# Order of the preparation in a split-float32 Strassen-Winograd LoRA kernel: loads of W, first work of TensorE, order of x's sums and low parts

## The edit

The slots are loaded first, then all four quarters of W, and x's first blocks after them (before: x's blocks stood between the second and third quarter). TensorE runs 18 matmuls of the identity with itself, as soon as the identity is set, into a bank that is written anew later. GpSimd interleaves the sums and low parts of the first pair of x in the order in which the products use them (before: four sums, then six low parts). VectorE turns the two tiles of the first pair much later, with a low part of W between them, and ScalarE's high parts of x and A move accordingly. The windows are unchanged.

```diff
--- before.py
+++ after.py
@@ -55,6 +55,8 @@
     C = OH // P
     BANK = 512
     CONSTANTS = 9
+    IDENT_SET = 2
+    WARM_UP = 18
     PEELED = 2
     assert PER == 2 and RR == Q and OH == BANK and (PAIRS - 2 * PEELED) % 2 == 0
 
@@ -283,12 +285,12 @@
                 if exists(p + 2):
                     load_A(p + 2, slots_of(p + 2))
 
+            sp.dma_start(slots[:, :], slots_dram).then_inc(slots_loaded, 16)
             load_W(B11)
             load_W(B12)
-            load_x_blocks(0)
-            sp.dma_start(slots[:, :], slots_dram).then_inc(slots_loaded, 16)
             load_W(B22)
             load_W(B21)
+            load_x_blocks(0)
             sp.wait_ge(slots_loaded, 16)
             of = slots_of(0)
             load_A(0, of)
@@ -339,19 +341,38 @@
             assert done[0] == CONSTANTS
 
 
-            pool.wait_ge(constants_set, CONSTANTS)
-            pool.wait_ge(x_turned_done, 2)
-            for i, (to, a, b, op) in enumerate(x_sums()):
+            def first_sum(i):
                 if i > 0:
                     pool.wait_ge(x_sum_done, i)
-                pool.tensor_tensor(to, a, b, op).then_inc(x_sum_done, 1)
-            pool.wait_ge(x_sum_done, 4)
-            for i in (A11_B11, S1_T1, A12_B21, A22_T4, S2_T2, S4_B22):
+                to, left, right, op = x_sums()[i]
+                pool.tensor_tensor(to, left, right, op).then_inc(x_sum_done, 1)
+
+            def first_x_low(i):
                 if i > 0:
                     pool.wait_ge(x_lo_done, i)
                 pool.wait_ge(x_hi_done, i + 1)
                 pool.tensor_tensor(x_lo[:, i], x_source(i), x_hi[:, i].bitcast(F32), ALU.subtract
                                    ).then_inc(x_lo_done, 1)
+
+            pool.wait_ge(constants_set, CONSTANTS)
+            pool.wait_ge(x_turned_done, 2)
+            first_sum(S1)
+            pool.wait_ge(x_sum_done, 1)
+            first_x_low(A11_B11)
+            pool.wait_ge(x_lo_done, 1)
+            first_x_low(S1_T1)
+            pool.wait_ge(x_lo_done, 2)
+            first_x_low(A12_B21)
+            pool.wait_ge(x_lo_done, 3)
+            first_sum(S3)
+            pool.wait_ge(x_sum_done, 2)
+            first_x_low(A22_T4)
+            pool.wait_ge(x_lo_done, 4)
+            first_sum(S2)
+            first_sum(S4)
+            pool.wait_ge(x_sum_done, 4)
+            first_x_low(S2_T2)
+            first_x_low(S4_B22)
             for p in range(LAST):
                 for n in range(2):
                     add_x_and_store(p, n)
@@ -443,27 +464,29 @@
             nc.scalar.activation(B_split[BIAS, 0], B_raw[BIAS, 0], ACT.Copy).then_inc(bias_done, 1)
             W_high(S1_T1, 0)
             W_high(S1_T1, 1)
-            for i in (A11_B11, S1_T1, A12_B21, A22_T4):
-                x_high(i, 0)
             W_high(S4_B22, 0)
             W_high(S4_B22, 1)
             W_high(A12_B21, 0)
             W_high(S2_T2, 0)
             W_high(A12_B21, 1)
             W_high(S2_T2, 1)
+            W_high(S3_T3, 0)
+            W_high(A22_T4, 0)
+            x_high(A11_B11, 0)
             A_high(0)
+            W_high(S3_T3, 1)
+            x_high(S1_T1, 0)
+            x_high(A12_B21, 0)
+            W_high(A22_T4, 1)
+            x_high(A22_T4, 0)
             x_high(S2_T2, 0)
             x_high(S4_B22, 0)
-            W_high(S3_T3, 0)
-            W_high(A22_T4, 0)
-            W_high(S3_T3, 1)
-            W_high(A22_T4, 1)
             windows(act, window)
     
         @block.vector
         def _(dve):
-            def turn_x(p):
-                for n in range(2):
+            def turn_x(p, tiles=range(2)):
+                for n in tiles:
                     dve.wait_ge(x_blk_loaded[n], (p + 1) * (16 * NQ))
                     if reused(p):
                         dve.wait_ge(x_hi_done, p * PRODUCTS)
@@ -630,7 +653,6 @@
             W_low(A11_B11, 1)
             W_low(S1_T1, 0)
             W_low(S1_T1, 1)
-            turn_x(0)
             dve.wait_ge(bias_done, 1)
             nc.vector.scalar_tensor_tensor(B_split[BIAS, 1], B_split[BIAS, 0].bitcast(F32), bias_part[BIAS, 0:1],
                                            B_raw[BIAS, 0], ALU.mult, ALU.add).then_inc(bias_done, 1)
@@ -642,11 +664,13 @@
             W_low(A12_B21, 0)
             W_low(S2_T2, 0)
             W_low(A12_B21, 1)
+            W_low(S2_T2, 1)
+            turn_x(0, [0])
+            W_low(S3_T3, 0)
+            turn_x(0, [1])
             A_difference(0)
-            W_low(S2_T2, 1)
+            W_low(A22_T4, 0)
             A_low(0)
-            W_low(S3_T3, 0)
-            W_low(A22_T4, 0)
             W_low(S3_T3, 1)
             W_low(A22_T4, 1)
             dve.wait_ge(x_sum_done, 4)
@@ -783,13 +807,17 @@
 
                 pe.wait_ge(W_lo_done, AT[i, h] + 1)
 
-            pe.wait_ge(constants_set, CONSTANTS)
+
+            pe.wait_ge(constants_set, IDENT_SET)
+            for _ in range(WARM_UP):
+                pe.matmul(acc[:, 7, 0:P], ident[:, :], ident[:, :], start=True, stop=True)
             for h in range(2):
                 turn_W(B11, A11_B11, h).then_inc(W_set, 1)
             for h in range(2):
                 turn_W(B12, S1_T1, h)
                 split(A11_B11, h)
                 if h == 0:
+                    pe.wait_ge(constants_set, CONSTANTS)
                     pe.wait_ge(minus_done, 1)
                 take_off(S1_T1, A11_B11, h).then_inc(W_set, 1)
             for h in range(2):
```

## The computation

```python
# x (128, 64, 1024) f32; itok_B_0_23 (128,) int32: the LoRA slot of each batch
# W (1024, 1024), b (1024,), lora_As (32, 1024, 16), lora_Bs (32, 16, 1024)
SCALING = 2.0
base_out = jnp.einsum('bti,oi->bto', x, W) + b
A  = lora_As[itok_B_0_23]
Bm = lora_Bs[itok_B_0_23]
lora_h   = jnp.einsum('bti,bir->btr', x, A)
lora_out = jnp.einsum('btr,bro->bto', lora_h, Bm)
out = x + base_out + lora_out * SCALING
```

## The kernel as it stood

| what | value |
|---|---|
| time, median of 3 runs | 739.07 us (739.04 to 739.59) |
| the profiled execution | 739.53 us, span 737.7 us, granted clock 0.996 |
| busy share of the span | PE 98%, VectorE 79%, ScalarE 51%, GpSimd 15% |
| chain that ended last | PE 96%, VectorE, DMA and ScalarE 1% each |
| TensorE's waits from 0 to 110 us | 6.0 us for the first quarter of W, 6.3 and 0.8 us for low parts of W; none after 40.39 us |
| the first product begins | 40.39 us |
| granted clock (1 is full speed, 2.4 GHz) | 1.00 from 0 to 25 us, 0.50 from 29.26 to 31.13, 1.00 from 37.48 to 39.60 |
| VectorE's wait for `h_parts` in the first window | 0.97 us, up to 53.10 us |

### Profiler output for the unedited kernel

How to read it: one execution, slowest core, us unless ns; L and a number is a source line. 1 busy time by engine, 2 the same in 40 slices (tenths; PEclk the granted TensorE clock), 3 DMA queues, 4 the chain that set the end, 5 groups by cost and what they waited for, 6 DMA issues and landing times.

```text
span 737.7 us, 18701 instructions
## 1 busy us (share of the span) xinstructions
PE 720.6 (98%) x5792; PEld 718.0 (97%) x5792; DVE 583.6 (79%) x971; ACT 372.7 (51%) x624; POOL 107.9 (15%) x148
## 2 busy tenths in 40 slices
PE   6699999999999999999999999999999999999997
PEld 6689999999999999999999999999999999999997
DVE  1798778877877887787788788788778778877874
ACT  3575444555544555554455555445555444555541
POOL 1611101111110111111011111011111101111110
PEclk9999999999999999999999999999999999999999
DMA  9335788997778898788889878878977787996754
GB/s 284 87 77 118 144 183 175 188 186 151 163 165 164 172 189 172 156 164 160 169 183 185 159 163 171 160 165 191 185 150 171 164 160 170 194 180 145 166 152 128
DMA packets 227817, 121.92 MB, mean 165 GB/s; under 512 B 206931, under 2 KB 207444, under 8 KB 227798
## 3 DMA queue, kind: packets, MB, share of 16 engines
q0 software_dynamic: 18000, 65.54, 39.4%
q1 hardware_dynamic: 209794, 56.13, 39.1%
q10 hardware_dynamic: 4, 0.01, 0.0%
HBM read 88.09 MB, written 33.55 MB: 165 GB/s over the span
## 4 chain that ended last, share of the span: by engine, by line
PE 96%; DVE 1%; DMA 1%; ACT 1%; POOL 0%; issue 0%; POOLq 0%
PE acc L672 31%; PE acc L679 30%; PE acc L676 29%; PE acc L708 4%; PE acc L768 2%; DMA W_lands<-in_L_cond_W 1%; DVE W_lo L626 1%; PE acc L778 1%; PE acc L759 0%; POOL x_sum L347 0%; DVE x_turned L471 0%; ACT TA_hi L433 0%; DVE TA_hi L500 0%; ACT x_hi L374 0%; ACT TB_hi L433 0%
## 5 line engine op out<-in xcount | busy, mean ns | idle before, releaser
L676 PE MATMUL acc<-W_lo,x_hi 128*128 128x256 f32 x1784 | 356.8, 282 | 0.0
L676 PEld LDWEIGHTS acc<-W_lo,x_hi 128*128 128x128 f32 x1784 | 295.4, 195 | 0.0
L672 PE MATMUL acc<-TA_hi,x_hi 128*128 128x256 f32 (+1 forms) x1024 | 219.7, 295 | 0.8 <-DVE W_lo L626 0.8
L679 PE MATMUL acc<-TA_hi,x_lo 128*128 128x256 f32 (+1 forms) x1024 | 213.2, 288 | 0.0
L395 ACT COPY held<-acc 128x512 f32<-128x512 f32 x127 | 74.6, 587 | 204.1 <-PE acc L679 204.1
L672 PEld LDWEIGHTS acc<-TA_hi,x_hi 128*128 128x128 f32 x1024 | 167.5, 195 | 1.2 <-DVE W_lo L626 1.2
L679 PEld LDWEIGHTS acc<-TA_hi,x_lo 128*128 128x128 f32 x1024 | 160.9, 196 | 0.0
L537 DVE TENSOR_TENSOR out_sb<-acc,held 128x512 f32<-128x512 f32 x126 | 86.8, 689 | 83.8 <-PE acc L708 43.9
L679 PE MATMUL acc<-TB_hi,x_lo 128*128 128x256 f32 x760 | 153.0, 283 | 0.0
L672 PE MATMUL acc<-TB_hi,x_hi 128*128 128x256 f32 x760 | 152.9, 282 | 0.0
L388 ACT ACTIVATE B_split<-B_raw 32x2048 fp32r<-32x2048 f32 x64 | 122.6, 1916 | 0.8
(11 more groups left out here) (64 smaller groups left out, 439.1 us busy)
## 6 DMA issues: line engine op xcount, KB each, us to landing
x_blk<-in_x SPq DMA_DIRECT2D x256, 128.0 KB, 6.0
out<-out_sb POOLq DMA_DIRECT2D x63, 512.0 KB, 4.0
out_sb<-in_x POOLq DMA_DIRECT2D x62, 512.0 KB, 6.1
A_raw<-in_L_cond_lora_As SPq DMA_DIRECT2D x128, 64.0 KB, 3.8
B_raw<-in_L_cond_lora_Bs SPq DMA_DIRECT2D x128, 64.0 KB, 2.1
W_lands<-in_L_cond_W SPq DMA_DIRECT2D x2, 1024.0 KB, 6.3
out_sb<-in_L_cond_W SPq DMA_DIRECT2D x1, 1024.0 KB, 5.5
held<-in_L_cond_W SPq DMA_DIRECT2D x1, 1024.0 KB, 7.9
```

What stands on the lines that cost most here:

```text
L672: pe.matmul(acc[:, 2 * at + n, 0:OQ + n * h_columns], left(x_hi, i, kt), columns(i, kt, n, h_columns), start=first and kt == 0, stop=False ...
L676: pe.matmul(acc[:, 2 * at + n, 0:OQ], left(x_hi, i, kt), W_lo[:, i, kt, OQ * n:OQ * (n + 1)], start=False, stop=False, skip_group_check=no ...
L679: last = pe.matmul(acc[:, 2 * at + n, 0:OQ + n * h_columns // 2], left(x_lo, i, kt), columns(i, kt, n, h_columns // 2), start=False, stop= ...
```

## Expected

TensorE was taken as the bound, the change acting only on the preparation. The 4 us gained are given back; 0.9 us for late hT plus 1.0 for the low clock end 1.9 later: 740.8 us, 8 in 10 between 738.2 and 742.7.

## Measured

Change in run time: +0.49%.

| | before | changed |
|---|---|---|
| median, timed together | 739.19 us (739.04 to 739.59) | 742.61 us (742.31 to 743.84) |
| ratio to before | | 1.0049, 95% interval 1.0037 to 1.0061 |
| profiled execution, span | 739.53 us, 737.7 us | 743.52 us, 741.7 us |
| first product begins | 40.39 us | 35.88 us |
| second transpose of x ends | 22.9 us | 32.9 us |

The change costs 3.4 us by the medians, 4.0 us in the two profiled executions. The last line of the table says where: the changed kernel is 4.5 us ahead at the first product, 1.2 us behind at the first LoRA products (58.30 against 57.13), 4.0 us behind at the second ones, and still 4.0 at the last. All of the loss arises between 36 and 83 us; each of the windows behind takes 21.65 us in both kernels.

The account below looks back on a forecast made before the run.

Parts of the forecast that it names:

- The first product begins near 36.3 us, 4 us earlier: End of the preparation: TensorE's preparation ends near 31 us and its first product begins near 36.3, 4 us earlier.
- TensorE's wait of 5.31 us in the middle of the preparation: TensorE before 29.26 us: moving the transposes and four high parts away closes most of the 5.31 us wait.
- The 0.5 us for the load of the slots: Start of the preparation: loading the slots first takes back about 0.5 us of the gain on W's turns.
- The term for the work on the identity: W's first 48 turns: with TensorE already at work on the identity, 48 x 56 ns give at most 2.7 us.
- The second transpose ends at 32.6, GpSimd at 46.6: Preparation of x: second transpose ends at 32.6 instead of 22.9 us, so GpSimd's ten operations end at about 46.6.
- VectorE's window begins near 46.6, `hT` is ready at 58.0, TensorE idles almost 5 us and resumes 0.9 us later than before: First window: VectorE begins near 46.6 instead of 43.65, hT at 58.0; TensorE idles almost 5 us, resuming 0.9 us later.
- The low clock after the wait costs about 1 us: TensorE after its wait for hT: granted clock of 0.50, as in 29.26 to 31.13 us before, costs about 1 us.
- Later windows have enough slack: Windows after the first: enough slack to run as they do now, so no further change in time.

## Afterwards

### Why the prediction had the direction and the mechanism right and the size wrong

The forecast was 740.8 us, 1.7 us over the kernel before (its own sum, 739.07 + 0.9 + 1.0, gives 741.0); the change cost 3.4 us. The main cause, outright: the two transposes of x's first pair end at 32.9 instead of 22.9 us, and the first pair's h can only be ready after GpSimd's ten operations (33.1 to 46.8 us) and 11.3 us of VectorE's first window. TensorE, which meanwhile had started its products 4.5 us earlier, stood idle 4.29 us in front of the LoRA products, went on 1.2 us later than in the kernel before, and then worked 5.7 us at half clock, which cost 2.8 us more. With five of GpSimd's ten operations given to VectorE, which was idle at that time, the wait and the low clock after it vanished and the kernel took 737.04 us, 0.9966 times the one before.

- "The first product begins near 36.3 us, 4 us earlier": right, 35.88, but not by the sizes of its terms alone. TensorE's preparation ended at 31.7 us, estimated at 31; what the first product waited for is GpSimd's first low part of x, the second operation behind the second transpose (32.9 to 35.8 us). TensorE's wait of 5.31 us in the middle of the preparation, which the forecast wanted mostly closed, was gone altogether. The 0.5 us for the load of the slots cost nothing: W's first load was issued at 1.2 and not 0.7 us, but TensorE came to W only at 7.78 us and didn't wait for it. The term for the work on the identity, at most 2.7 us, was too high. The 36 records of that work (18 matmuls, two records each) ran at 174 ns each (6.26 us) and ended at 7.78 us, so W's turns began there and not at 6.00; ScalarE could take the first quarter's first half at 9.87 instead of 9.79 us, and the second at 11.75 instead of 12.72. One microsecond was gained. With that work and GpSimd's new order put into the kernel before, and nothing else, the LoRA products began 0.78 us earlier and the time was 738.70 against 739.44 us, a ratio of 0.9995 with an interval of 0.9985 to 1.0005.
- "The second transpose ends at 32.6, GpSimd at 46.6": right, 32.9 and 46.8. Ten operations of about 1.3 us each; their order doesn't move their end. With four sums first and six low parts behind them, as in the kernel before, and all else as in the changed kernel, `hT` was ready at 58.5 instead of 58.2 us, although the first product began at 40.34.
- "VectorE's window begins near 46.6, `hT` is ready at 58.0, TensorE idles almost 5 us and resumes 0.9 us later than before": right, 46.93, 58.2, 4.29 and 1.2 us. That the idle time came near is in part luck. A TensorE 4.5 us ahead that resumes 1.2 us late would idle 5.7 us. The forecast put the low clock behind TensorE's other wait, the one before the first product, at nothing; the clock was near 0.50 there from about 36.8 to 40.2 us, and TensorE came to the LoRA products 18.1 us behind its first product and not 16.7, 1.4 us later. This came out of the wait for `hT` and so cost nothing in the end.
- "The low clock after the wait costs about 1 us": this is the step that failed. It cost 2.8 us (24.44 us between two LoRA starts instead of 21.65). The mechanism was right: with the wait filled by 17 matmuls of the identity the clock stayed at 1.00, the distance fell to 21.80 us and the time to 741.23 us, from 1.0049 to 1.0022 times the kernel before. But I had taken the price from a stretch of the profile before that ended at 31.13 us because that was where I had cut it. The clock was still low behind the cut. These are further stretches of the kernel before; the granted clock is the last column but two:

```profile
29.00:32.00 3.00, 2.74 (x9) 2.36 (x10) 2.46 (x3) 1.40 (x2) 2.84 (x3) 0.51 0.79 178
32.00:33.00 1.00, 1.00 (x8) 1.00 (x8) 0.57 (x1) 0.39 (x1) 0.92 (x2) 0.77 1.10 249
```

From 29 to 33 us about 3.4 us were at half clock, about 0.2 of them before TensorE's work began again at 29.26, so that case alone would have said 1.6 us. And one case is not the price of the next: after 58.30 us the low clock lasted 5.73 us of work. With 2.8 in place of 1.0, and 1.2 in place of 0.9, the sum gives 4.0 us, which is what the two profiled executions differ by; the medians differ by 3.4 us.

- "Later windows have enough slack": right, they take 21.65 us in both kernels, and nothing of the loss was won back.

The Trainium skill, page "TensorE: Matmul & The Clock Gate", section "Terms", gives the penalty of a throttled stretch as its time times (1 - K/N), which is one half at 1.2 GHz. The trace agrees where TensorE is busy: 5.73 us at 0.50 give 2.87, and 2.79 were measured.

Open: how much of the loss comes from x's loads standing behind W's, by itself. Loads, transposes and ScalarE's high parts of x were only ever put back together. In the trace VectorE had no wait before either transpose, so the loads were not what held them up; a kernel with the transposes late and the loads early was not tried.

### What to carry to other kernels

An earlier start of the bottleneck engine is worth only what the next thing it needs allows: follow the other engines' chain to their next meeting point (here h of the first pair), and check whether the work moved out of the way now ends later there. Interleaving the preparation in the order of use helps the first use and leaves the last one where it was. Price an idle wait of TensorE as the wait plus half of the stretch at half clock behind it, and read that stretch to its end, until the granted clock is back at 1.00. A wait that is absorbed by a later one, as the first was here, costs nothing of its own.

### What the runs showed of the hardware that I had not expected

- The stretch of work at half clock behind a wait of TensorE had no fixed length. It was about 3.2 us behind a wait of 5.31 us in the kernel before and 4.7 us behind the same wait in the kernel before with the work on the identity and GpSimd's new order; in the changed kernel and its variants it was 3.4, 4.8 and 5.1 us behind waits of 4.19, 4.18 and 4.17 us, 5.7 behind one of 4.29 and 4.0 behind one of 8.29. Half of each is its price, 1.6 to 2.9 us, and one case doesn't give the next.
- Nor did the low clock always begin at the same place. Before the first product the wait was the same in the changed kernel and in the same kernel with TensorE's later wait filled by matmuls of the identity (4.19 and 4.18 us), yet the clock fell after the wait in the one (0.94 in 35.88 to 36.88) and within it in the other (0.63 in 34 to 35), and it was low until about 40.2 and about 41.1 us. Executions of one kernel differ in this too: with half of GpSimd's work on VectorE, those with a mean granted clock of 0.998 took 736.39 to 736.88 us, one with 0.996 took 737.04 and those with 0.994 took 737.51 to 737.91 us.
- The same 36 records on the identity took 5.9 to 7.1 us in the five profiled kernels that have them, and what stands behind them moved along. In the changed kernel and three variants of it W's turns began at 7.78, 8.14, 8.38 and 8.64 us, and the second transpose of x ended at 32.93, 33.30, 33.37 and 33.62 us. Differences of some tenths of a microsecond between two profiles of these kernels say nothing of an edit.
- The granted clock reads 1.00 from the start of the span, but the first 36 records on the identity took 174 ns each, and the 48 records right behind them about 121 ns each (5.82 us). The Trainium skill, page "TensorE: Matmul & The Clock Gate", section "What's actually happening", says that the default state is throttled and activity releases it. The durations agree with that, the column of the granted clock doesn't show it; so a cold start is read from the durations of the first matmuls.
